# A fused attention and mixture-of-experts block on one core: the last attention pass in another order

## The chip, the cores and the metric

The kernel runs on one core of a Trainium2 chip. The metric is the device time of one execution in microseconds (us). Five engines work side by side: TensorE (PE, matmuls and transposes), VectorE (DVE), ScalarE (ACT), GpSimd (POOL, here the issuer of indirect DMAs) and SyncE (SP, the issuer of plain DMAs). Each executes its own instruction list strictly in the order in which it is written, and waits on semaphores that the others raise.

## The reference

```python
x = x + tanh(g_xattn[0]) * xattn(layernorm(x), ctx, ctx)      # 8 batches of (128, 256)
x = x + tanh(g_ffn[0]) * moe(layernorm(x))
# xattn: per batch 8 heads of 16 rows; q, k l2-normalised per head; softmax(5 * q.k) over 256 columns
# moe, on 1024 tokens of width 256, with 32 experts of hidden width 176:
scores = softmax(x2d @ wg_router.T); topk_w, topk_idx = top_k(scores, 6)
topk_w = topk_w / sum(topk_w)
pos = cumsum(one_hot(topk_idx.reshape(-1))) - 1               # place of a token in its expert's rows
xe[expert, pos] += x2d[token]                                 # where pos < 384
ye = (silu(xe @ w_gate) * (xe @ w_up)) @ w_down               # each expert
y = sum over the 6 of ye[expert, pos] * topk_w
sh = (silu(x2d @ ws_gate) * (x2d @ ws_up)) @ ws_down          # shared expert, hidden width 352
return y + sh
```

All in float32.

## The kernel before

A token tile is one batch: 128 tokens of width 256, so there are B = 8 of them, numbered 0 to 7. The work has three stages.

**Attention and routing (to about 83 us).** A software pipeline over t. In pass t, TensorE makes the scores of batch t and the weighted sums of batch t-1, and the second layernorm's output z of batch t-2 is transposed (`turn_z`, L368) and multiplied with the router's weights (`logits`, L377). VectorE finishes attention (`att_over_den`, `add_residual`), takes the statistics (`stats2`, `mean_var2`), normalises (`ln2`, L862), copies the transposed z (`copy_zT`), and picks the six best experts (`top_logit`, `top_six`, `pick_logits`, `neg_top_logit`, `chosen_experts`, `rank_base`). ScalarE gives the reciprocal of the softmax's sum (`inv_den`), the inverse standard deviation (`inv_std2`) and the exponentials of the logits (`exp_logits`, L656). One pass later come the token's rank in its expert (`positions` on TensorE, L383) and `slot_keys`, `top_keys`, `destinations`, `kept_exps`, `weight_sum`, `inv_weight_sum`, `weights` on VectorE, which I call the routing of a batch below. When both the destinations and the weights of a batch are there, GpSimd scatters its rows to the experts' rows in HBM with six indirect DMAs (`scatter`, L1192). Batch 7 is the last; its steps stand in pass t = B + 1 = 9.

**Shared expert (about 81 to 116 us).** For each batch b: `z_high` (ScalarE) and `z_low` (VectorE) split z in two parts, `sh_gate_up(b)` makes 12 matmuls, `sh_silu(b)` (L664) and `sh_hidden(b)` (L958) the hidden row, `sh_turn(b)` (L398) transposes it, `sh_hidden_high(b)` and `sh_hidden_low(b)` split it, `sh_down(b)` (L406) makes 9 matmuls, `sh_base(b)` adds the result to x. `sh_down(0)` stands behind `sh_turn(0)`, `sh_gate_up(2)`, `sh_turn(1)`, `positions(7)` and the counting of each expert's rows. `sh_gate_up(b)` goes to half b % 2 of a buffer. The sets of ScalarE's functions are loaded as tables: `Exp` and `Ln` share one set, `Silu` is in another. No load is written in the kernel beyond the first; each is put in where the function needs one.

**Experts (about 114 us to the end).** SP loads the experts' rows once all scatters have landed (L274), and 32 experts follow at about 4.2 us each, each with its three weight matrices.

The order of instructions is written out by hand on every engine; no planner is used. The steps that the change touches stand on TensorE in the loop at L447 to L480, on ScalarE at L697 to L739 and on VectorE at L999 to L1059. Around the change TensorE's order is:

```python
                if t == B + 1:
                    sh_gate_up(1)
                if t >= 2:
                    turn_z(t - 2)
```

and ScalarE's is `inv_std2(7)`, `sh_silu(0)`, `sh_silu(1)`, `z_high(2)`, `sh_hidden_high(0)`, `z_high(3)`, `exp_logits(7)`, `sh_silu(2)`.

Of the kernel before, what the change touches and what calls it, by code (L numbers as in the profile page):

```python
# [14 lines left out]
B, T = 8, 256  # L15
# [31 lines left out]
def flamingo_block_kernel(nc, x, ctx_kv, g_xattn, g_ffn, wg_router, w_gate, w_up, w_down,  # L47
# [4 lines left out]
    with ExitStack() as ctx:  # L52
# [261 lines left out]
        def _(pe):  # L314
# [62 lines left out]
            def logits(b):  # L377
                pe.wait_ge(s_zT, b + 1)
                for c in range(KC):
                    last = pe.matmul(logit_ps, zT[:, b, c, :], wrT[:, c, :], start=c == 0, stop=c == KC - 1)  # L380
                last.then_inc(s_lg, 1)
# [34 lines left out]
            def sh_gate_up(b):  # L416
                pe.wait_ge(s_zh, b + 1)
                pe.wait_ge(s_zl, b + 1)
                if b >= 2:
                    pe.wait_ge(s_h_s, b - 1)  # L420
                for k in range(2):
                    for c in range(KC):
                        x_hi, x_lo = (z_r[:, b % 2, part, c * P:(c + 1) * P] for part in range(2))
                        last = three_passes(score_ps[:, b % 2, k, 0:FS],
                                            (x_hi, wsgu_r[:, 0, k, c, :], x_lo, wsgu_r[:, 1, k, c, :]), c == 0, c == KC - 1)
                last.then_inc(s_shps, 1)
# [20 lines left out]
            for t in range(1, B + 2):  # L447
                if t < B:
                    scores(t, 0)
                if t == 2:  # L450
                    pe.wait_ge(s_setup, 2)
                    pe.wait_ge(s_wrT, 1)
                if 1 <= t <= B:
                    pv(t - 1, 0)
                if t + 2 < B:
                    sumsq(t + 2)
                if t + 1 < B:
                    turn_v(t + 1)
                if 1 <= t <= B:
                    pv(t - 1, 1)  # L460
                if t == B:
                    pv(t - 1, 2)
                    pv(t - 1, 3)
                if t == B + 1:
                    sh_gate_up(1)
                if t >= 2:
                    turn_z(t - 2)
                if t < B:
                    scores(t, 1)
                if t >= 2:  # L470
                    logits(t - 2)
                if 1 <= t < B:
                    pv(t - 1, 2)
                    pv(t - 1, 3)
                if t == B:
                    pe.wait_ge(s_wsh_lo, 4)
                    pe.wait_ge(s_p, 2 * B)
                    sh_gate_up(0)
                if 2 <= t <= B:
                    positions(t - 2)  # L480
# [122 lines left out]
        def _(act):  # L603
# [45 lines left out]
            def z_high(b):  # L649
                act.wait_ge(s_zT, b + 1)  # L650
                if b >= 2:
                    act.wait_ge(s_shps, b - 1)
                    act.wait_ge(s_zl, b - 1)
                act.copy(z_r[:, b % 2, 0, :], zT[:, b, :, :].rearrange("p c n -> p (c n)")).then_inc(s_zh, 1)

            def exp_logits(b):  # L656
                act.wait_ge(s_lg, b + 1)
                act.wait_ge(s_negm, b + 1)
                act.activation(ex[:, b, :], logit_ps, ACT.Exp, bias=negm[:, b:b + 1],
                               accum_out=esum[:, b:b + 1]).then_inc(s_ex, 1)  # L660
# [3 lines left out]
            def sh_silu(b):  # L664
                act.wait_ge(s_shps, b + 1)
                if b >= 2:
                    act.wait_ge(s_h_s, b - 1)
                act.activation(sgs[:, b % 2, :], score_ps[:, b % 2, 0, 0:FS], ACT.Silu).then_inc(s_sg_s, 1)
# [28 lines left out]
            for t in range(1, B + 2):  # L697
                if t >= 2:
                    inv_den(t - 2)
                if t >= 3:  # L700
                    exp_logits(t - 3)
                if t < B:
                    exp_scores(t, 0)
                if t >= 2:
                    inv_std2(t - 2)
                if t + 1 < B:
                    copy_v(t + 1)
                if t + 2 < B:
                    inv_norms(t + 2)
                if t < B:  # L710
                    exp_scores(t, 1)
                if t + 3 < B:
                    squares(t + 3)
                if t == B - 1:
                    z_high(0)
                    z_high(1)
            sh_silu(0)
            sh_silu(1)
            z_high(2)
# [7 lines left out]

            sh_hidden_high(0)
            z_high(3)
            exp_logits(B - 1)  # L730
            for b in range(2, B + 1):
                if b < B:
                    sh_silu(b)
# [60 lines left out]
        def _(dve):  # L794
# [36 lines left out]
            def live(b):  # L831
                return 0 <= b < B
# [19 lines left out]
            def stats2(b):  # L852
                if live(b):
                    dve.wait_ge(s_x2, b + 1)
                    dve.bn_stats(st2[:, b, :], x2[:, b, :]).then_inc(s_st2, 1)
# [50 lines left out]
            def kept_exps(b):  # L906
                if live(b):
                    dve.wait_ge(s_ex, b + 1)
                    dve.scalar_tensor_tensor(out=kept[:, b % 2, :], in0=ex[:, b, :], scalar=1.0, in1=chosen[:, b, :],
                                             op0=ALU.mult, op1=ALU.mult, accum_out=wsum[:, b:b + 1]).then_inc(s_kept, 1)  # L910

            def weight_sum(b):
                if live(b):
                    dve.wait_ge(s_kept, b + 1)
                    dve.scalar_tensor_tensor(out=wden[:, b:b + 1], in0=esum[:, b:b + 1], scalar=1e-20, in1=wsum[:, b:b + 1],
                                             op0=ALU.mult, op1=ALU.add).then_inc(s_wden, 1)

            def inv_weight_sum(b):
                if live(b):
                    dve.wait_ge(s_wden, b + 1)  # L920
                    dve.reciprocal(wrec[:, b:b + 1], wden[:, b:b + 1]).then_inc(s_wrec, 1)

            def weights(b):
                if live(b):
                    dve.wait_ge(s_wrec, b + 1)
                    dve.tensor_scalar(zrow[:, b, R_W:R_W + E], kept[:, b % 2, :], wrec[:, b:b + 1], tg[:, 1:2],
                                      ALU.mult, ALU.mult).then_inc(s_w, 1)
# [23 lines left out]
            def z_low(b):  # L951
                dve.wait_ge(s_zh, b + 1)
                if b >= 2:
                    dve.wait_ge(s_shps, b - 1)
                dve.tensor_tensor(z_r[:, b % 2, 1, :], zT[:, b, :, :].rearrange("p c n -> p (c n)"),
                                  z_r[:, b % 2, 0, :].bitcast(F32), ALU.subtract).then_inc(s_zl, 1)

            def sh_hidden(b):  # L958
                dve.wait_ge(s_sg_s, b + 1)
                if b >= 2:  # L960
                    dve.wait_ge(s_hps_s, b - 1)
                dve.tensor_tensor(hs[:, b % 2, :], score_ps[:, b % 2, 1, 0:FS], sgs[:, b % 2, :], ALU.mult).then_inc(s_h_s, 1)
# [33 lines left out]
            ln1_stats(3)  # L996
            normalise(1)
            dve.wait_ge(s_tg, 1)
            for t in range(B + 3):  # L999
                slot_keys(t - 3)  # L1000
                top_keys(t - 3)
                att_over_den(t - 2)
                destinations(t - 3)
                add_residual(t - 2)
                if t - 3 < B - 1:
                    kept_exps(t - 3)
                stats2(t - 2)
                if t - 3 < B - 1:
                    weight_sum(t - 3)
                mean_var2(t - 2)  # L1010
                if t - 3 < B - 1:
                    inv_weight_sum(t - 3)
                stats1(t + 4)
                if t - 3 < B - 1:
                    weights(t - 3)
                mean_var1(t + 4)
                ln2(t - 2)
                copy_zT(t - 2)
                if t == B + 1:
                    sh_hidden(0)  # L1020
                    z_low(2)
                ln1(t + 3)
                normalise(t + 2)
                top_logit(t - 2)
                top_six(t - 2)
                pick_logits(t - 2)
                neg_top_logit(t - 2)
                chosen_experts(t - 2)
                rank_base(t - 2)
                if t == B + 1:  # L1030
                    sh_hidden(1)
                if t == B - 1:
                    z_low(0)
                    z_low(1)
            dve.wait_ge(s_cnt, 1)
            dve.tensor_scalar(counts[:, :], pos_ps, -1.0, None, ALU.mult).then_inc(s_cnts, 1)
            dve.tensor_reduce(cmax[:, :], pos_ps, AX.X, ALU.min).then_inc(s_cmax, 1)
# [271 lines left out]
```

## Time and profile before

| What | Value |
|---|---|
| Median of 3 runs | 274.49 us (274.02 to 277.62) |
| The profiled execution's own time | 275.08 us |
| Its span | 273.2 us, 6752 instructions |
| PE matmul busy | 241.3 us (88%) |
| DVE busy | 209.4 us (77%) |
| ACT busy | 169.3 us (62%) |
| POOL busy | 171.4 us (63%) |
| Mean granted clock of TensorE | 0.961 of full speed |

Engine times are sums over the span. The profiled execution took 1.9 us more than its span, for what lies around it, and 0.59 us more than the median.

### The profile page before, as it was taken

What the parts mean: (1) busy time and instruction counts of PE and PEld (TensorE: products, weight loads), DVE (VectorE), ACT (ScalarE), POOL (GpSimd) and SP (SyncE); (2) the same over time, 40 slices, a digit from 0 to 9 for tenths busy, and PEclk for the clock granted to TensorE, in tenths of its full rate; (3) what the DMA queues carried; (4) which work ended last, traced back from release to release, by engine and by line L of the source; (5) the groups of instructions that cost most, each with busy time, mean ns of one, the idle gap of its engine ahead of it and who ended that gap; (6) DMA issues with size and microseconds to landing.
All of it is one profiled execution on the core that took longest, in us unless ns stands there. A gap on an engine that the chain in (4) does not pass through costs nothing.

```text
span 273.2 us, 6752 instructions
## 1 busy us (share of the span) xinstructions
PE 241.3 (88%) x2108; PEld 204.9 (75%) x2108; DVE 209.4 (77%) x605; ACT 169.3 (62%) x367; POOL 171.4 (63%) x146
## 2 busy tenths in 40 slices
PE   8779999999897799989999999999999999998200
PEld 6445555555556799879999999999999999997200
DVE  2539776764576565569999999999999999998244
ACT  4599889876644733366676767766677667774000
POOL 4336447777777771005758777687777888888800
PEclk9999999999999899999999999999999999999655
DMA  6999999833349986706999999999999995434477
GB/s 192 265 388 385 368 359 349 303 138 131 121 157 289 357 299 195 255 22 158 229 266 251 255 267 261 242 261 241 268 246 253 273 239 75 53 38 50 66 210 250
DMA packets 61108, 61.66 MB, mean 226 GB/s; under 512 B 6800, under 2 KB 59408, under 8 KB 61072
## 3 DMA queue, kind: packets, MB, share of 16 engines
q1 hardware_dynamic: 49264, 47.04, 54.6%
q0 software_dynamic: 11520, 14.18, 25.4%
q8 instruction: 18, 0.29, 0.4%
q14 instruction: 18, 0.15, 0.2%
q10 hardware_dynamic: 288, 0.00, 0.1%
HBM read 33.40 MB, written 29.88 MB: 232 GB/s over the span
## 4 chain that ended last, share of the span: by engine, by line
PE 78%; DVE 6%; ACT 5%; DMA 5%; issue 2%; SPq 1%; POOL 1%; POOLq 1%; DVEq 0%; ACTq 0%
PE score_ps L395 28%; PE bank L395 20%; PE bank L363 8%; PE score_ps L345 6%; PE score_ps L490 5%; PE bank L535 5%; ACT probs L633 3%; DMA acc<-probs,tok_a 2%; PE bank L321 2%; PE bank L380 1%; DMA arena<-in_ctx_dram 1%; DMA probs<-acc 1%; SPq L303 1%; PE bank L403 1%; PE bank L374 1%
## 5 line engine op out<-in xcount | busy, mean ns | idle before, releaser
L1228 POOL DMA_INDIRECT acc<-probs,tok_a x64 | 106.7, 1667 | 49.1 <-DVE tok_a L1106 23.1
L395 PE MATMUL score_ps<-parts_a 128*128 128x352 f32 x256 | 74.2, 333 | 0.4 <-issue 0.4
L395 PE MATMUL bank<-parts_a,parts_b 88*128 88x256 f32 x384 | 61.3, 296 | 1.1 <-DVE parts_b L1084 1.0
L1200 POOL DMA_INDIRECT slot_rows<-zrow,dest x48 | 47.9, 997 | 16.0 <-issue 13.9
L395 PEld LDWEIGHTS bank<-parts_a,parts_b 88*128 88x128 f32 x384 | 49.7, 190 | 1.6 <-issue 1.5
L395 PEld LDWEIGHTS score_ps<-parts_a 128*128 128x128 f32 x256 | 46.4, 188 | 0.6 <-issue 0.6
L395 PE MATMUL score_ps<-parts_a,parts_b 128*128 128x352 f32 x128 | 41.0, 320 | 0.0
L745 ACT ACTIVATE probs<-score_ps 128x176 f32<-128x176 f32 x64 | 20.3, 317 | 33.2 <-PE score_ps L395 33.2
L633 ACT ACTIVATE probs<-score_ps 128x2048 f32<-128x2048 f32 x16 | 30.0, 1876 | 9.9 <-PE score_ps L345 9.3
L1045 DVE TENSOR_TENSOR parts_a<-arena,parts_a 128x704 fp32r<-128x704 f32 x32 | 28.5, 892 | 4.5 <-ACT parts_a L725 0.8
L1099 DVE TENSOR_SCALAR probs<-bank,xs 128x256 f32<-128x256 f32 x64 | 30.4, 475 | 1.0 <-issue 0.6
L1084 DVE TENSOR_TENSOR parts_b<-bank,parts_b 88x256 fp32r<-88x256 f32 x64 | 26.4, 412 | 0.0
L757 ACT CAST parts_a<-score_ps 128x512 fp32r<-128x512 f32 x32 | 18.7, 585 | 12.3 <-PE score_ps L490 12.3
L725 ACT CAST parts_a<-arena 128x704 fp32r<-128x704 f32 x32 | 25.0, 782 | 0.0
L535 PE MATMUL bank<-cst,probs 128*88 128x128 f32 x128 | 24.6, 273 | 0.0
L395 PEld LDWEIGHTS score_ps<-parts_a,parts_b 128*128 128x128 f32 x128 | 24.3, 190 | 0.0
L751 ACT CAST parts_b<-bank 88x256 fp32r<-88x256 f32 x64 | 23.6, 368 | 0.1
L1051 DVE TENSOR_TENSOR parts_b<-score_ps,parts_a 128x512 fp32r<-128x512 f32 x32 | 21.7, 678 | 2.1 <-ACT parts_a L757 2.1
L1078 DVE TENSOR_TENSOR parts_a<-arena,parts_a 88x512 fp32r<-88x512 f32 x32 | 21.7, 678 | 0.2 <-ACT parts_a L762 0.2
L1090 DVE TENSOR_TENSOR probs<-score_ps,probs 128x176 f32<-128x176 f32 x64 | 21.2, 331 | 0.7 <-ACT probs L745 0.7
L345 PE MATMUL score_ps<-arena 32*128 32x256 f32 x256 | 18.3, 400 | 3.0 <-ACT probs L633 1.8
L490 PE MATMUL score_ps<-cst,xs 128*128 128x128 f32 x128 | 19.3, 273 | 0.7 <-issue 0.7
(117 smaller groups left out, 383.5 us busy)
## 6 DMA issues: line engine op xcount, KB each, us to landing
slot_rows<-empty SPq DMA_DIRECT2D x4, 2560.0 KB, 19.6
xs<-slot_rows SPq DMA_DIRECT2D x32, 320.0 KB, 4.1
arena<-in_L_ffn_w_gate_dram SPq DMA_DIRECT2D x32, 176.0 KB
arena<-in_L_ffn_w_up_dram SPq DMA_DIRECT2D x32, 176.0 KB
arena<-in_L_ffn_w_down_dram SPq DMA_DIRECT2D x32, 176.0 KB
acc<-zero_row SPq DMA_DIRECT2D x2, 1024.0 KB
xs<-in_x_dram SPq DMA_DIRECT2D x8, 128.0 KB, 3.2
arena<-in_ctx_dram SPq DMA_DIRECT2D x8, 128.0 KB, 3.4
```

The lines of the kernel that those rows point to most:

```text
L345: last = pe.matmul(pair_ps[:, i, c * T:(c + 1) * T], qkn[q, b % QK, 0, c * P:(c + 1) * P], qkn[q, b % QK, 1 + a, :], start=True, stop=True)
L395: mm = pe.matmul(ps, x_part, w_part, start=first and i == 0, stop=last and i == 2)
L490: last = pe.transpose(bank[par][:, k * P:(k + 1) * P], slot[:, r, t, c * P:(c + 1) * P], ident)
L535: last = pe.transpose(bank[4 + t][0:FH, c * P:(c + 1) * P], h[:, t, c * FH:(c + 1) * FH], ident)
L633: act.activation(probs[:, b % 2, a, :, :], pair_ps, ACT.Exp, scale=ALPHA * UNSHIFT * UNSHIFT).then_inc(s_p, 1)
L725: act.copy(wgu_r[:, par, 0, :, :], wgu[:, r, :, :]).then_inc(s_gh, 1)
L751: act.copy(hT_r[:, t, 0, :], bank[4 + t][0:FH, 0:2 * P]).then_inc(s_hTh[t], 1)
L1045: dve.tensor_tensor(wgu_r[:, par, 1, :, :], wgu[:, r, :, :], wgu_r[:, par, 0, :, :].bitcast(F32), ALU.subtract).then_inc(s_gl, 1)
L1084: dve.tensor_tensor(hT_r[:, t, 1, :], bank[4 + t][0:FH, 0:2 * P], hT_r[:, t, 0, :].bitcast(F32), ALU.subtract).then_inc(s_hTl[t], 1)
L1099: dve.tensor_scalar(ysc[:, e % YR, t, :], bank[6 + t][:, 0:T], slot_weight(e, r, t), None, ALU.mult).then_inc(s_ys[t], 1)
L1200: pool.indirect_dma_start(out=slot_dram[:, :], out_offset=bass.IndirectOffsetOnAxis(ap=dest[:, b, k:k + 1], axis=0), in_=zrow[:, b, :], in ...
L1228: pool.indirect_dma_start(out=acc_dram[r % 2][:, :], out_offset=bass.IndirectOffsetOnAxis(ap=tok_a[:, e % YR, t:t + 1], axis=0), in_=ysc[: ...
```

## The change

On TensorE `sh_gate_up(1)` moves behind `turn_z(7)` and `logits(7)`. On ScalarE `exp_logits(7)` moves from behind `z_high(3)` to ahead of `sh_silu(0)`. On VectorE the pass of batch 7 is written out: its attention end and `ln2(7)` come ahead of the routing of batch 6, whose `weights` come last, behind all of batch 7's expert choice; `sh_hidden(0)`, `z_low(2)` and `sh_hidden(1)` come behind that. The routing of batch 7 keeps its place among the steps that follow. No instruction is added or taken out by hand, and no DMA is moved in its queue.

```diff
@@ TensorE, pass t
-                if t == B + 1:
-                    sh_gate_up(1)
                 if t >= 2:
                     turn_z(t - 2)
                 if t < B:
                     scores(t, 1)
                 if t >= 2:
                     logits(t - 2)
+                if t == B + 1:
+                    sh_gate_up(1)
@@ ScalarE
+            exp_logits(B - 1)
             sh_silu(0)
             sh_silu(1)
             z_high(2)
...
             sh_hidden_high(0)
             z_high(3)
-            exp_logits(B - 1)
@@ VectorE
-            for t in range(B + 3):
+            for t in range(B + 1):
...
+            att_over_den(B - 1)
+            add_residual(B - 1)
+            stats2(B - 1)
+            mean_var2(B - 1)
+            ln2(B - 1)
+            slot_keys(B - 2)
+            top_keys(B - 2)
+            copy_zT(B - 1)
+            destinations(B - 2)
+            top_logit(B - 1)
+            top_six(B - 1)
+            pick_logits(B - 1)
+            neg_top_logit(B - 1)
+            chosen_experts(B - 1)
+            rank_base(B - 1)
+            kept_exps(B - 2)
+            weight_sum(B - 2)
+            inv_weight_sum(B - 2)
+            weights(B - 2)
+            sh_hidden(0)
+            z_low(2)
+            sh_hidden(1)
+            slot_keys(B - 1)
+            top_keys(B - 1)
+            destinations(B - 1)
```

## Rows read from the trace of the kernel before

**Rows 1.** Busy time by stretch; columns are start:end us, length, busy us, clock, DMA

```profile
84.90:88.00 3.10, 1.16 (x8) 0.80 (x8) 1.79 (x7) 2.89 (x6) 2.49 (x3) 0.99 1.05 333
88.00:91.20 3.20, 3.20 (x12) 3.16 (x13) 1.76 (x9) 2.31 (x6) 2.30 (x3) 0.50 1.07 371
...
94.00:116.00 22.00, 21.34 (x154) 20.68 (x154) 13.36 (x39) 7.13 (x22) 6.97 (x7) 1.00 0.77 258
```

**Rows 2.** Chain of waits, 78 to 96 us: start, duration, what

```profile
85.49 1.28 ACT L668
...
87.95 0.86 PE bank L403 x3
```

**Rows 3.** Timeline of ACT: start, duration, line, tiles, idle before and its releaser

```profile
79.83 0.42 ACT L641 ACTIVATE rden<-lnden 128x256 f32<-128x256 f32 x1
81.89 0.29 ACT L659 ACTIVATE ex<-bank,negm 128x32 f32<-128x32 f32 x1 [1.64 <-DVE negm L877]
...
86.79 0.82 ACT L668 ACTIVATE probs<-score_ps 128x352 f32<-128x352 f32 x2
...
89.71 1.28 ACT L659 ACT_TABLE_LOAD   x1
...
91.40 1.28 ACT L668 ACT_TABLE_LOAD   x1
...
97.32 0.47 ACT L668 ACTIVATE probs<-score_ps 128x352 f32<-128x352 f32 x1 [3.45 <-PE score_ps L395]
```

**Rows 4.** Timeline of DVE

```profile
81.64 0.15 DVE L877 TENSOR_SCALAR negm<-m 128x1 f32<-128x1 f32 x1
...
82.10 0.18 DVE L904 TENSOR_TENSOR rank<-chosen,cst 128x32 f32<-128x32 bf16 x1
82.97 0.19 DVE L936 SCALAR_TENSOR_TENSOR key<-bank,rank 128x32 f32<-128x32 f32 x1 [0.69 <-PE bank L390]
...
83.31 0.40 DVE L839 TENSOR_TENSOR att<-bank,rden 128x256 f32<-128x256 f32 x1
...
85.51 0.41 DVE L865 TENSOR_SCALAR zrow<-x,mv,rstd 128x256 f32<-128x256 f32 x1 [0.21 <-ACT rstd L647]
...
87.28 0.53 DVE L962 TENSOR_TENSOR probs<-score_ps,probs 128x352 f32<-128x352 f32 x1 [0.40 <-ACT probs L668]
87.93 0.43 DVE L955 TENSOR_TENSOR z_r<-zT,z_r 128x256 fp32r<-128x256 f32 x1
...
94.15 0.18 DVE L909 SCALAR_TENSOR_TENSOR kept<-ex,chosen 128x32 f32<-128x32 f32 x1
```

**Rows 5.** Timeline of PE

```profile
80.23 0.63 PE L380 MATMUL bank<-wrT,zT 128*128 128x32 f32 x4 [0.52 <-DVE zT L850]
...
85.98 0.44 PE L374 MATMUL bank<-cst,zrow 128*128 128x128 f32 x2 [1.03 <-DVE zrow L865]
86.93 0.63 PE L380 MATMUL bank<-wrT,zT 128*128 128x32 f32 x4 [0.52 <-DVE zT L850]
...
88.47 3.49 PE L395 MATMUL score_ps<-wsgu_r,z_r 128*128 128x352 f32 x12
...
94.04 1.31 PE L395 MATMUL bank<-wsd_r,parts_a 128*128 128x256 f32 x9 [1.21 <-DVE parts_a L970]
95.19 2.10 PE L395 MATMUL score_ps<-wsgu_r,z_r 128*128 128x352 f32 x12
...
113.92 0.60 PE L490 MATMUL score_ps<-cst,xs 128*128 128x128 f32 x4
```

**Rows 6.** Timeline of POOL, the scatters of batches 6 and 7

```profile
87.38 0.97 POOL L1200 DMA_INDIRECT slot_rows<-zrow,dest  x1 [0.30 <-issue]
...
95.94 0.97 POOL L1200 DMA_INDIRECT slot_rows<-zrow,dest  x1 [0.87 <-DVE zrow L926]
```

**Rows 7.** Timeline of SP, the loads of the experts' rows

```profile
104.95 4.38 SPq L236 DMA_DIRECT2D xs<-slot_rows  x8
```

**Rows 8.** Instructions that write or read xs, 95 to 118 us

```profile
DMA to landing us min/median/max: 3.0/5.8/7.3
```

More of the change, by code:

```diff
@@ L1004, in _ @@
                 add_residual(t - 2)
-                if t - 3 < B - 1:
-                    kept_exps(t - 3)
+                kept_exps(t - 3)
                 stats2(t - 2)
-                if t - 3 < B - 1:
-                    weight_sum(t - 3)
+                weight_sum(t - 3)
                 mean_var2(t - 2)
-                if t - 3 < B - 1:
-                    inv_weight_sum(t - 3)
+                inv_weight_sum(t - 3)
                 stats1(t + 4)
-                if t - 3 < B - 1:
-                    weights(t - 3)
+                weights(t - 3)
                 mean_var1(t + 4)
@@ L1018, in _ @@
                 copy_zT(t - 2)
-                if t == B + 1:
-                    sh_hidden(0)
-                    z_low(2)
                 ln1(t + 3)
@@ L1029, in _ @@
                 rank_base(t - 2)
-                if t == B + 1:
-                    sh_hidden(1)
                 if t == B - 1:
```

## Prediction

> **What bounds the kernel now.** I read the busy time by stretch first. From 94 to 116 us, the steady part of the shared expert, PE is busy 21.34 of 22.00 us at the full clock [rows 1]; the reader should see that nothing there can absorb a delay, nor be shortened by ScalarE or VectorE. The experts behind it come after it in PE's order. So the change matters by one number: how much earlier or later PE can start `sh_down(0)`, now 94.04 [rows 5], from where the rest runs at PE's own pace. Ahead of that PE is idle often: 1.16 of 3.10 us busy from 84.9 to 88.0 [rows 1].
>
> Next, the chain of waits through that gap. It passes a table load on ScalarE at 85.49 (1.28 us), the first Silu and the transposes of `sh_turn(0)` at 87.95 [rows 2]. The first Silu's input is finished by about 82.8, before PE goes on; what holds the Silu back is its place behind `inv_std2(7)`, which releases `ln2(7)` at 85.51, and then the load [rows 2, 4]. After `sh_turn(0)` come `sh_gate_up(2)`, `sh_turn(1)`, the positions of batch 7, the counts, and `sh_down(0)`. Last, the timelines: who waits for whom on each engine around these steps.
>
> **The change, part by part.**
>
> *Layernorm of batch 7 ahead of the routing of batch 6 (VectorE).* Now `att_over_den(7)` starts at 83.31, behind `slot_keys(6)`, which sat idle for PE until 82.97. Its own input, rden, was there at 79.83 + 0.42 = 80.25 [rows 3, 4]. In the new order it starts as `rank_base(6)` ends: 82.10 + 0.18, less 0.09 by which independent instructions overlap here (`top_keys(6)` to `att`), is 82.19. Gain 1.12. The steps from there to `ln2(7)` keep their order and waits; two small routing steps no longer stand between, but each step waits for the one before anyway, so I count 1.11 and nothing more. `ln2(7)` starts at 84.40 instead of 85.51.
>
> *`sh_gate_up(1)` behind `turn_z(7)` and `logits(7)` (PE).* `turn_z(7)` starts 0.47 behind `ln2(7)` (85.51 to 85.98), so at 84.87, and `logits(7)` 0.95 later (85.98 to 86.93), at 85.82 [rows 4, 5]. PE now stands idle from 82.95 to 84.87 where it did `sh_gate_up(1)`; what is queued behind that wait is `sh_gate_up(1)` itself, from 86.29 to 88.4 by the 2.10 of its like [rows 5]. `sh_silu(1)` wants it only at 89.5 (below), so I cost the move at nothing; the cover is 1.1 us. In a low-clock stretch it would take up to 3.49 [rows 5] and end at 89.8: 0.3 lost.
>
> *`exp_logits(7)` ahead of the first Silu (ScalarE).* It waits for negm(7). For batch 6 negm ended at 81.64 + 0.15 = 81.79, 1.56 behind the start of its logits at 80.23; so now 85.82 + 1.56 = 87.38. The Exp starts 0.10 later (81.79 to 81.89): 87.48 [rows 3 to 5]. Between the end of the load ahead of `exp_logits(7)` (89.71 + 1.28 = 90.99) and the next load at 91.40 lie 0.41 for the Exp and the read of its sum; so the Silu's load starts at 87.89. It is 1.28 long, and the Silu comes 1.30 behind its start (85.49 to 86.79): 89.19. Silu(0) was at 86.79 [rows 2, 3]. **It is 2.40 later.** Queued behind the waiting Exp are both Silus, `z_high(2)` and `sh_hidden_high(0)`.
>
> Could the load be hidden under the wait? The load at 91.40 began while `sh_gate_up(2)`, the input of its Silu, was still running (to 88.47 + 3.49 = 91.96) [rows 3, 5]: a load goes ahead of its own Silu's wait. But it can't go ahead of the Exp, which needs the other set and stands before it. So the Silu load is now at the end of the chain layernorm, transpose, logits, negm, Exp.
>
> *Behind the Silu.* `sh_hidden(0)` 0.49 after it, `sh_turn(0)` 1.16 after it (86.79 to 87.95), z_low(2) 1.14 after it, `sh_gate_up(2)` 1.68 after it (to 88.47) [rows 2 to 5]: 89.68, 90.35, 90.33 and 90.87. VectorE must be free then: `rank_base(7)` starts 0.46 behind negm's start (81.64 to 82.10), so 87.69, `kept_exps(6)` 0.10 later, and its routing takes 0.92 from there (94.15 to 95.94 - 0.87) [rows 4, 6], to 88.7. It is, by 1.0 us.
>
> *Two table loads fall away.* Silu, Exp, Silu becomes Exp, Silu: the loads at 89.71 and 91.40 go, 2.56 us of ScalarE. I cost this at nothing on the path: behind the first Silu after them ScalarE is idle 3.45 us, waiting for PE [rows 3], and PE's `sh_down(0)` waited for VectorE [rows 5]. The loads were covered by PE's work.
> The Trainium skill (ScalarE: Activation LUTs, What ACT_TABLE_LOAD costs) prices every switch at about 2.66 us, a load of 1283 ns and a drain of 1380 ns. The load agrees; no drain shows, since the Silu starts 1.30 behind the load's start [rows 2, 3]. By that page the two would free 5.3 us of ScalarE, on an engine that is off the path either way.
>
> *Routing of batch 6 later (VectorE, then GpSimd).* Its weights are ready at 88.7, and GpSimd takes 0.87 to start after such a wait: 89.6 instead of 87.38 [rows 6]. Queued behind are the scatters of batches 6 and 7. Batch 7 starts at 95.94 now, waiting for weights(7), which stand behind the same `sh_down(0)` chain and move by 2.4 too; batch 6's delay of 2.2 thus ends before batch 7 starts. SP's loads of the experts' rows (104.95 now, issued when all scatters have landed) move to 107.4; the slowest landing is 7.3 after issue [rows 7, 8], so 114.7 at most. The first is wanted by `turn_slots(0)`, 113.92 + 2.4 = 116.3 [rows 5]. Cost nothing; cover 1.6 us. SP's weight loads keep their place and their trigger.
>
> **The sum.** Path: silu(0) +2.40, `sh_turn(0)`, `sh_gate_up(2)` and `sh_down(0)` the same, nothing given back: about **+2.4 us**. Bounds: the chain can't be faster than logits to negm of batch 6 (no slack was in it), and the wakings and overlaps taken from single rows may be off by 0.2 each way, so +2.2 to +2.7 with the 0.3 of `sh_gate_up(1)`.
> One term is not in the code. From 88.0 to 91.2 the granted clock was 0.50, the lower level of 1.2 GHz, after the stretch of 84.9 to 88.0 in which PE was idle nearly two thirds of the time [rows 1]. `sh_gate_up(2)` took 3.49 there against 2.10 [rows 5]: 1.39. The new order has two idle stretches, 82.95 to 84.87 and 88.4 to 90.35. The term stays (0), goes (-1.4) or comes twice (+1.4).
> Against the profiled execution the sum gives 275.08 + 2.4 = 277.5. That one stands 0.59 above the median and holds the low stretch; I don't know how many of the other runs do. Taking the same mix for both kernels, the median goes from 274.49 to **276.9**.
>
> **The rivals.**
> 1. *The clock stays up for `sh_gate_up(2)`.* The low stretch falls away, or begins after the first idle stretch and falls on `sh_gate_up(1)`, where cover hides it. For: that first gap of 1.9 us comes earlier. Against: the second gap lies right ahead of `sh_gate_up(2)`. +2.4 - 1.4 = +1.0: 275.5.
> 2. *A second low stretch on the path*, +2.4 + 1.4: 278.3. For: more idle time of PE in all. Against: after 92 PE was idle too and the clock was at 1.00 in the stretch behind it [rows 1].
> 3. *Not slower: the two table loads pay in full.* Place: ScalarE between `z_high(3)` and `sh_silu(2)`. If the next PE step had really waited for ScalarE there, 2.56 comes off and 2.40 goes on: -0.2, 274.3. It decides if anything ahead of `sh_down(0)` waits for a result of ScalarE later than 89.7. Against it stands 3.45 us of idle ScalarE behind the load [rows 3]; for it, only that a wait for several semaphores is put down to one.
> The Trainium skill (ScalarE: Activation LUTs, Table sets: the hidden batching unit) says to batch calls by set, all of one before the other; this change does just that, and by its price of a switch this rival would give -2.9.
> 4. *The rows arrive late.* If GpSimd's delays add up rather than overlap (+2.2 and +2.4 = 4.6), SP's loads come at 109.6, the slowest lands at 116.9 and PE waits 0.6: 277.5.
>
> **How the numbers follow.** Forecast 0.45; clock stays up 0.30; second stretch 0.10; loads pay 0.08; rows late 0.03; 0.04 for a change that does nothing measurable. The range 275.0 to 278.5 takes in the first two with the uncertainty of ±0.3 and of the mix of clocks, and most of the second stretch; about 0.15 is left out. A measurement here tells about 2% from no change, or 5.5 us. No case reaches that; the loose run of 277.62 before says how one may come near. Faster 0.01, within 0.96, slower 0.03.
>
> **What the profile of the changed kernel would show.** One table load between 84 and 98 us instead of three, at about 87.9; `ln2(7)` at 84.4, Exp(7) at 87.5, Silu(0) at 89.2, `sh_turn(0)` at 90.35, `sh_down(0)` at 96.4 with a low stretch or 95.0 without; the scatter of batch 6 at 89.6, SP's loads at 107.4 or 106; from 96.4 on the same rhythm. The prediction is wrong if `sh_down(0)` starts before 94.5, or if it starts late and the end does not move with it.

## The result and the profile after

The changed kernel took 279.26 us (median of 20 runs, 276.18 to 282.95), the kernel before 275.91 us in its 20 runs beside them (272.97 to 280.75). The ratio, taken over undisturbed runs, is 1.0115 with a 95% interval of 1.0082 to 1.0148: **slower by 0.8 to 1.5%, some 3.2 us**. The forecast was slower by 2.4 us and 276.9 us, with a range of 275.0 to 278.5. Direction and mechanism came out; the time lies 0.8 us above the range.

The profiled execution took 276.18 us (span 274.3), 1.1 us more than that of before. Timelines of the changed kernel, in the order PE, ACT, DVE, POOL, SP; columns as in the rows of before:

```profile
84.91 0.44 PE L374 MATMUL bank<-cst,zrow 128*128 128x128 f32 x2 [1.97 <-DVE zrow L865]
85.86 0.63 PE L380 MATMUL bank<-wrT,zT 128*128 128x32 f32 x4 [0.52 <-DVE zT L850]
86.33 3.32 PE L395 MATMUL score_ps<-wsgu_r,z_r 128*128 128x352 f32 x12
90.53 0.52 PE L403 MATMUL bank<-cst,probs 128*128 128x128 f32 x3 [0.89 <-DVE probs L962]
91.03 2.17 PE L395 MATMUL score_ps<-wsgu_r,z_r 128*128 128x352 f32 x12
...
95.30 1.32 PE L395 MATMUL bank<-wsd_r,parts_a 128*128 128x256 f32 x9 [1.23 <-DVE parts_a L970]
```

```profile
87.68 0.29 ACT L659 ACTIVATE ex<-bank,negm 128x32 f32<-128x32 f32 x1 [3.27 <-DVE negm L877]
87.86 0.19 ACT L659 ACTIVATION_READ_ACCUMULATOR ex<-bank,negm 128x1 f32 x1
88.07 1.28 ACT L668 ACT_TABLE_LOAD   x1
89.37 0.82 ACT L668 ACTIVATE probs<-score_ps 128x352 f32<-128x352 f32 x2
```

```profile
82.23 0.42 DVE L839 TENSOR_TENSOR att<-bank,rden 128x256 f32<-128x256 f32 x1
...
84.44 0.41 DVE L865 TENSOR_SCALAR zrow<-x,mv,rstd 128x256 f32<-128x256 f32 x1 [0.60 <-ACT rstd L647]
...
86.77 0.33 DVE L882 COPY top<-m 128x6 f32<-128x6 f32 x1
...
87.43 0.15 DVE L877 TENSOR_SCALAR negm<-m 128x1 f32<-128x1 f32 x1
```

```profile
89.60 0.97 POOL L1217 DMA_INDIRECT slot_rows<-zrow,dest  x1 [2.50 <-DVE zrow L926]
```

```profile
106.22 3.97 SPq L236 DMA_DIRECT2D xs<-slot_rows  x8
```

Against [rows 2 to 5] the reader sees the chain move as one piece. `ln2(7)` is earlier by 1.07 (85.51 to 84.44), but Silu(0) is later by 2.58 (86.79 to 89.37), since it stands behind negm, Exp and the one table load left. `sh_turn(0)` is later by 2.58, `sh_gate_up(2)` by 2.56. Then 1.3 us come back: `sh_gate_up(2)` took 2.17 here and 3.49 before, so `sh_down(0)` moved only from 94.04 to 95.30. The low clock had fallen on `sh_gate_up(1)` (3.32 instead of 2.16), where nobody waited. PE's last matmuls moved by 1.29 (252.64 to 253.93), as `sh_down(0)` did (1.26), and the execution by 1.1. This one execution is the first rival to the letter; but the measured difference over many runs is three times as large, and that is what the experiments had to explain.

### The profile page after: what moved, and what is told of

Read it like the earlier page. It is cut to its first block, busy times and chain, and to the rows that moved or that the text cites. A ratio compares the mean times of both kernels' runs of the same rounds, so it can differ in the third digit from the quotient of the medians.

```text
span 274.3 us, 6750 instructions
## 1 busy us (share of the span) xinstructions
PE 240.7 (88%) x2108; PEld 204.1 (74%) x2108; DVE 209.7 (76%) x605; ACT 166.8 (61%) x365; POOL 171.2 (62%) x146
## 4 chain that ended last, share of the span: by engine, by line
PE 77%; DVE 7%; ACT 5%; DMA 4%; issue 2%; SPq 1%; POOL 1%; POOLq 1%; DVEq 0%; ACTq 0%
PE score_ps L395 27%; PE bank L395 20%; PE bank L363 8%; PE score_ps L345 6%; PE score_ps L490 5%; PE bank L535 5%; ACT probs L633 3%; DMA acc<-probs,tok_a 2%; PE bank L321 2%; PE bank L380 1%; DMA arena<-in_ctx_dram 1%; PE bank L374 1%; SPq L303 1%; DMA probs<-acc 1%; DVE arena L813 1%
```

## The experiments

Every kernel ran in five rounds beside the kernel before on its chip. Beside the time I use one more number that each run lists, its mean granted clock: (1 - clock) x span is the full-clock time lost to the low clock over the whole run, "clock loss" below. It counts idle engine time too, also what lies behind PE's last matmul, so only its differences between kernels speak, and only as means over many runs. Two of the 75 runs of the kernel before in these sessions took 484.86 and 486.13 us, with a listed clock of 1.00; nothing here explains them, and the means below leave them out.

### The changed kernel twice more

> The changed kernel once more, beside the others on one chip. Theory P (path and clock): the chain layernorm, logits, negm, Exp, table load, Silu puts sh_turn(0) 2.6 us later, and the low clock comes more often over the two idle stretches of PE ahead of sh_turn(0), so the mean is 2.5 to 4 us above before (ratio 1.009 to 1.015), with the single run anywhere from +1.1 to +6. Rival N (noise alone): only the chain counts and the clock treats both kernels alike; ratio 1.009.

> The changed kernel a third time, beside the next two on one chip. Both theories: 277 to 281 us; what it is for is its difference to the two that fill one idle stretch each.

Measured: 280.12 us (279.27 to 281.79, 6 runs), ratio 1.0183 (1.0122 to 1.0244); and on another chip 280.74 (276.57 to 283.48, 6 runs), ratio 1.0105 (0.9989 to 1.022). The mean clock loss was 14.0 and 12.9 us, in the first 20 runs 12.6; of the kernel before in the same sessions 11.0 each. Busy time by stretch (start:end, length, then PE, PEld, DVE, ACT, POOL busy, clock, DMA share, GB/s) of the profiled execution of the first, and its `sh_gate_up(1)`, `sh_gate_up(2)` and `sh_down(0)`:

```profile
84.90:88.00 3.10, 2.58 (x11) 2.35 (x11) 1.68 (x11) 0.21 (x2) 1.74 (x2) 0.52 1.09 367
88.00:91.20 3.20, 3.00 (x12) 2.47 (x10) 1.27 (x7) 2.63 (x6) 1.18 (x2) 0.50 1.03 338
91.20:95.50 4.30, 4.02 (x15) 3.70 (x14) 0.86 (x2) 0.88 (x4) 3.38 (x4) 0.52 1.01 308
```

```profile
86.58 3.87 PE L395 MATMUL score_ps<-wsgu_r,z_r 128*128 128x352 f32 x12
...
91.80 3.75 PE L395 MATMUL score_ps<-wsgu_r,z_r 128*128 128x352 f32 x12 [0.28 <-issue]
...
97.64 1.31 PE L395 MATMUL bank<-wsd_r,parts_a 128*128 128x256 f32 x9 [1.21 <-DVE parts_a L970]
```

Its Silu(1), which the first set's profile shows without a wait:

```profile
90.49 0.46 ACT L668 ACTIVATE probs<-score_ps 128x352 f32<-128x352 f32 x1 [0.54 <-PE score_ps L395]
```

The same code, with the clock at its lower level of 1.2 GHz for 10 us on end: `sh_down(0)` at 97.64 instead of 95.30. Here ScalarE did wait for `sh_gate_up(1)`, 0.54 us, and `sh_gate_up(2)` came 0.77 later than in the first profile (91.80 for 91.03). In the third set's profile the low clock begins later and hits `sh_gate_up(2)` alone:

```profile
86.32 2.16 PE L395 MATMUL score_ps<-wsgu_r,z_r 128*128 128x352 f32 x12
...
91.03 3.72 PE L395 MATMUL score_ps<-wsgu_r,z_r 128*128 128x352 f32 x12
```

Three profiles of one program, and `sh_down(0)` at 95.3, 97.6 and 96.8.

### sh_gate_up(1) put back

```diff
                 if t == B:
                     pv(t - 1, 2)
                     pv(t - 1, 3)
+                if t == B + 1:
+                    sh_gate_up(1)
                 if t >= 2:
                     turn_z(t - 2)
```

and its two lines behind `logits` taken out.

> Changed kernel, with sh_gate_up(1) alone put back ahead of turn_z(7). The chain through the Silu does not hold it, so with equal clock both theories give the time of the changed kernel: sh_turn(0) at 90.5 again. Theory P: PE now has one idle stretch, 84.9 to 90.5 but for 1 us of transposes and logits, ahead of sh_gate_up(2), so the low clock falls on sh_gate_up(2) in nearly every run: +1.4 on the changed kernel where that one escaped it, 278 us and more in the median, sh_down(0) near 96.7. Rival N: within 0.3 us of the changed kernel.

Measured: 279.54 us (277.58 to 283.55, 6 runs), ratio 1.0128 (1.0053 to 1.0203), against 280.12 of the changed kernel on the same chip. In its profile:

```profile
90.36 0.87 PE L403 MATMUL bank<-cst,probs 128*128 128x128 f32 x3 [4.03 <-DVE probs L962]
90.88 3.87 PE L395 MATMUL score_ps<-wsgu_r,z_r 128*128 128x352 f32 x12
```

The order on PE costs nothing in itself, as the prediction had it: `sh_turn(0)` stays at 90.4, against 90.53 in the first profile of the changed kernel. After 4.03 us of idleness `sh_gate_up(2)` runs low, and the time is above 278 as the first theory said. But it is not above the changed kernel, whose runs had lost more than I took for it, so this run doesn't part the two theories by its time.

### PE's idle stretches filled

After, and before likewise with 2 and 1 in place of 4 and 4:

```diff
+            def fill(i, n):
+                for _ in range(n):
+                    pe.matmul(bank[i][:, 0:T], zero_row[:, 0:P], zero_row[:, :], start=True, stop=True)
...
+                if t == B + 1:
+                    pe.wait_ge(s_lnden, B - 1)
+                    pe.wait_ge(s_att, B - 1)
+                    fill(4, 4)
                 if t >= 2:
                     turn_z(t - 2)
...
+            fill(4, 4)
             sh_turn(0)
```

Four such matmuls took 1.89 to 1.97 us in the traces.

> Changed kernel, with 4 matmuls of zeros (256 columns, some 0.43 us each) for PE in each of its two idle stretches, ahead of turn_z(7) and ahead of sh_turn(0). Their result goes to a bank that nobody reads. Theory P: the clock stays at its upper level from 80 to 95 us, the chain stays, so the time is 1 to 1.5 us below the changed kernel's mean and stands at before + 1 to + 2.5, and the runs lie closer together. Rival N: no difference to the changed kernel, or slower by what the extra matmuls hold up.

> Kernel before, with 2 such matmuls of zeros ahead of turn_z(7) and 1 ahead of sh_turn(0). Theory P: the low stretch at 88 to 91 us goes, sh_gate_up(2) takes 2.1 instead of 3.5, so up to 1.4 us faster than before in the runs that had it, 0.5 to 1.4 in the mean. Rival N: same as before.

Measured, on one chip: after_warm 276.95 us (275.12 to 283.67, 12 runs), ratio 1.0014 (0.997 to 1.0059); before_warm 274.28 us (272.53 to 278.68, 12 runs), ratio 0.9943 (0.9896 to 0.9989). The mean clock loss is 9.3 and 9.5 us, equal. The stretch 88.0 to 91.2 and `sh_down(0)`, first of after_warm, then of before_warm:

```profile
88.00:91.20 3.20, 2.94 (x15) 2.17 (x14) 1.88 (x6) 2.63 (x5) 1.36 (x2) 1.00 1.07 347
...
95.24 1.31 PE L395 MATMUL bank<-wsd_r,parts_a 128*128 128x256 f32 x9 [1.22 <-DVE parts_a L980]
```

```profile
88.00:91.20 3.20, 3.02 (x21) 2.67 (x20) 1.92 (x10) 2.64 (x7) 2.38 (x3) 1.00 1.09 356
...
92.78 1.31 PE L395 MATMUL bank<-wsd_r,parts_a 128*128 128x256 f32 x9 [1.21 <-DVE parts_a L980]
```

**In the traces this pair settles the path.** With the clock at 1.00 in both, `sh_down(0)` differs by 2.46 us and PE's last matmuls by 2.51 (below): that is the change of order alone. The times say the same, less sharply: the medians differ by 2.67 us, the ratios by 0.7% or 2.0 us, and the intervals of the two ratios are half a per cent wide to each side. By the medians the filling gave the kernel before 2.5 us and the changed kernel 3.2 on the same chip (276.81 and 280.12); for the kernel before the ratio says 1.6 and the profiles 1.26 (94.04 to 92.78), so the 2.5 has some of the runs' spread in it.

The runs lie no closer together, though; that part of the expectation failed. The traces show where a spread comes from that the low clock ahead of `sh_down(0)` doesn't explain. PE's last matmuls and the last indirect DMA by which GpSimd adds the experts' results, of the kernel before, after_warm and before_warm:

```profile
252.64 1.66 PE L395 MATMUL bank<-parts_a,parts_b 88*128 88x256 f32 x12 [0.97 <-DVE parts_b L1084]
257.64 1.54 POOL L1228 DMA_INDIRECT acc<-probs,tok_a  x1 [0.30 <-issue]
```

```profile
253.86 1.66 PE L395 MATMUL bank<-parts_a,parts_b 88*128 88x256 f32 x12 [0.96 <-DVE parts_b L1111]
260.72 1.54 POOL L1255 DMA_INDIRECT acc<-probs,tok_a  x1 [0.30 <-issue]
```

```profile
251.35 1.67 PE L395 MATMUL bank<-parts_a,parts_b 88*128 88x256 f32 x12 [0.96 <-DVE parts_b L1094]
260.07 1.54 POOL L1238 DMA_INDIRECT acc<-probs,tok_a  x1 [0.30 <-issue]
```

GpSimd's last call starts 3.3, 5.2 and 7.0 us behind the end of PE's last matmul, and the time follows it: before_warm's profiled execution took 277.77 us and after_warm's 278.38, only 0.6 apart, with PE 2.5 apart. In all fourteen profiles the lag is one of these three, one call (1.54 and 0.30 of idleness) apart; what puts GpSimd a call or two behind in an execution is not shown. So a single execution's time can be 3.7 us off while everything up to PE's end is as it should be.

### One idle stretch filled

The changed kernel with the filling ahead of `turn_z(7)` alone, and ahead of `sh_turn(0)` alone.

> Changed kernel with PE's first idle stretch alone (ahead of turn_z(7)) filled with 4 matmuls of zeros. Theory P1 (either idle stretch brings the low clock by itself): the second one still lies ahead of sh_gate_up(2), which runs low in part of the runs; 278 us, between after_warm (277.0) and the changed kernel (280.1). Rival P2 (only both together bring it): as after_warm, 277, sh_gate_up(2) at 2.2 us in the profile.

> Changed kernel with the second idle stretch alone (ahead of sh_turn(0)) filled. Theory P1: the low clock comes in part of the runs after the first idle stretch, falls on sh_gate_up(1) and on the filling itself, which then takes 3.4 instead of 1.9 us and holds sh_turn(0) up by 1 to 2 us; 277.5 to 279 us. Rival P2: as after_warm, 277.

Measured, beside the third set of the changed kernel (280.74): the first stretch filled 280.32 (277.59 to 283.3, 6 runs), clock loss 12.0; the second filled 279.22 (276.0 to 283.08, 6 runs), clock loss 11.7. Their `sh_gate_up(2)`:

```profile
91.07 3.42 PE L395 MATMUL score_ps<-wsgu_r,z_r 128*128 128x352 f32 x12
```

```profile
90.83 2.18 PE L395 MATMUL score_ps<-wsgu_r,z_r 128*128 128x352 f32 x12
```

In that execution the second idle stretch by itself brought the low clock onto `sh_gate_up(2)`: the rival P2 falls. For the first stretch by itself it stays open: the profiled execution shows no low clock, while the clock loss lies above the 9.3 of the kernel with both filled. With six runs each the times don't tell more.

### Exp(7) put back

The changed kernel, with `exp_logits(B - 1)` behind `z_high(3)` again, and PE's idle stretches filled with 4 and 2.

> Changed kernel with exp_logits(7) alone put back behind z_high(3), and matmuls of zeros in PE's idle stretches (4 and 2) so that the clock is out of the comparison. It parts the lost 2.5 us between ScalarE's order and VectorE's. Theory P: the Silu load no longer waits for the logits, silu(0) starts at 85.7; then sh_hidden(0), which stands behind weights(6) on VectorE, holds: 88.6, sh_turn(0) 89.3, sh_down(0) about 93.8, so some 1.2 us slower than before_warm (274.3) and 1.4 us faster than after_warm (277.0): 275.5. Rival S (ScalarE's order is all of it): 274.3 or less.

Measured: 275.93 us (274.62 to 278.32, 12 runs), ratio 1.0024 (0.9982 to 1.0066). Silu(0), `sh_hidden(0)` behind `weights(6)`, `sh_turn(0)` and `sh_down(0)`:

```profile
85.58 0.46 ACT L678 ACTIVATE probs<-score_ps 128x352 f32<-128x352 f32 x1
```

```profile
88.30 0.30 DVE L936 TENSOR_SCALAR zrow<-kept,wrec,tg 128x32 f32<-128x32 f32 x1
88.51 0.52 DVE L972 TENSOR_TENSOR probs<-score_ps,probs 128x352 f32<-128x352 f32 x1
```

```profile
89.08 0.55 PE L403 MATMUL bank<-cst,probs 128*128 128x128 f32 x3
...
93.98 1.31 PE L395 MATMUL bank<-wsd_r,parts_a 128*128 128x256 f32 x9 [1.21 <-DVE parts_a L980]
```

`sh_down(0)` stands between 92.78 (before_warm) and 95.24 (after_warm). So by the traces ScalarE's order costs 1.3 us, and VectorE's place for `sh_hidden(0)` would cost 1.2 on its own, the layernorm's gain already taken off. The times don't show the first: the ratio is that of after_warm (1.0024 and 1.0014), though the medians differ by 1.0. Putting back one of the two is not enough: in the changed kernel the second loss is hidden under the first.

### More table loads

```diff
             exp_logits(B - 1)
+            act.activation(junk[:, 0:1], ln_eps[:, :], ACT.Silu)
+            act.activation(junk[:, 1:2], ln_eps[:, :], ACT.Exp)
```

> before_warm with two more switches of the table set behind exp_logits(7): a Silu and an Exp on one column whose results nobody reads, so 2.57 us of loads and 0.6 us of functions more on ScalarE between z_high(3) and sh_silu(2). Theory P: covered by PE's work; the time of before_warm, within 0.5 us. Rival L (the loads that the change removed were worth their duration): 2.5 to 3 us slower than before_warm.

Measured: 275.39 us (274.4 to 281.17, 12 runs), ratio 0.9983 (0.9947 to 1.0019), 1.1 above before_warm's 274.28 (on another chip). Silu(2) and the transposes that need it:

```profile
95.23 0.47 ACT L679 ACTIVATE probs<-score_ps 128x352 f32<-128x352 f32 x1
```

```profile
96.31 0.55 PE L404 MATMUL bank<-cst,probs 128*128 128x128 f32 x3 [0.43 <-DVE probs L975]
```

Neither theory: 3.0 us more on ScalarE made PE wait. The medians say 1.1 us for it, the traces 1.5: from `sh_down(0)` (92.64) to PE's last matmuls (252.67) it is 160.0 us, where before_warm has 158.6. So ScalarE's slack there is 3.0 - 1.5 = 1.5 us by the traces, 1.9 by the medians. It was positive, hence the two loads that the change removed bought nothing. But "off the path either way" was too wide: one switch fewer was free, two more were not.

### The layernorm first, and nothing else

VectorE's order of the changed kernel, except that `sh_hidden(0)` and `z_low(2)` stand right behind `copy_zT(7)` and `sh_hidden(1)` behind `rank_base(7)`; PE and ScalarE as before. The second kernel adds `sh_hidden_low(0)` ahead of `slot_keys(7)` and one matmul of zeros ahead of `sh_turn(0)`.

> Only the layernorm of batch 7 comes ahead of batch 6's routing on VectorE; sh_hidden(0), z_low(2), sh_hidden(1), sh_gate_up(1) and exp_logits(7) keep the places of the kernel before. Theory P: silu(0) at 85.7 instead of 86.8, sh_turn(0) 86.9 instead of 87.95, so 1.0 us faster than before with the same clock, and a little more since PE idles less: ratio 0.994 to 0.997. Rival V: the routing of batch 6 behind the expert choice of batch 7 delays VectorE ahead of slot_keys(7), nothing is left: ratio 1.00.

> z_first, with sh_hidden_low(0) moved ahead of slot_keys(7), and one matmul of zeros ahead of sh_turn(0) (4 times 256 columns are not needed, since PE has no longer gap). Theory P: sh_down(0) waits for the counts and no more, near 91.6 against 92.8 in before_warm, so 1.2 us faster than before_warm: 273.1 in the median, ratio to before 0.988 to 0.991. Rival V: VectorE is busy up to there, slot_keys(7) comes later by the 0.6 of sh_hidden_low(0), and the move gives nothing over z_first.

Measured: z_first 273.52 us (272.4 to 277.63, 12 runs), **ratio 0.9912 (0.9871 to 0.9954)**; the second 273.53 us (271.25 to 275.98, 12 runs), ratio 0.9913 (0.9872 to 0.9953). `sh_gate_up(2)` and `sh_down(0)` of z_first, then `sh_down(0)` of the second:

```profile
87.70 2.18 PE L395 MATMUL score_ps<-wsgu_r,z_r 128*128 128x352 f32 x12
...
91.96 1.31 PE L395 MATMUL bank<-wsd_r,parts_a 128*128 128x256 f32 x9 [1.21 <-DVE parts_a L970]
```

```profile
91.00 1.33 PE L395 MATMUL bank<-wsd_r,parts_a 128*128 128x256 f32 x9 [0.41 <-DVE cmax L1060]
```

So the layernorm ahead of the routing was a good move, spoilt by what came with it. It gives more than its 1.0 us: `sh_down(0)` is earlier by 2.08 (94.04 to 91.96), and `sh_gate_up(2)` ran at the full clock, 2.18 instead of 3.49. PE has no long idle stretch left, and the clock loss is 9.3, as with filling, without any. In the second, PE now waits 0.41 for the counts where it waited 1.21; the step is visible in the trace, but the medians don't part from z_first's.

### The routing of batch 6 woven into the waits

```diff
             mean_var2(B - 1)
-            ln2(B - 1)
             slot_keys(B - 2)
+            kept_exps(B - 2)
             top_keys(B - 2)
+            weight_sum(B - 2)
+            ln2(B - 1)
+            inv_weight_sum(B - 2)
+            destinations(B - 2)
+            weights(B - 2)
             copy_zT(B - 1)
```

The later places of these steps are taken out.

> z_first_low_warm with the routing of batch 6 woven into the waits of batch 7's layernorm on VectorE (slot_keys, kept_exps, top_keys, weight_sum in the 0.6 us in which ln2(7) waits for rstd, the rest between ln2(7) and copy_zT(7)), and away from the place behind sh_hidden(1). Theory P: ln2(7) is later by 0.2 us at most, the scatter of batch 6 starts at 87.4 as before instead of 90.6, SP's loads of the rows at about 102.5 instead of 107.4; sh_down(0) at 90.8 to 91.0. PE sets the time, so 273 us, as z_first_low_warm or 0.2 less. Rival G (the rows' late arrival had begun to count there): 1 us less or more than z_first_low_warm.

Measured: 273.42 us (271.57 to 278.07, 12 runs), ratio 0.9913 (0.9868 to 0.9958), the same as the two above. SP's loads of the rows, first of z_first_low_warm, then of the woven kernel:

```profile
107.35 4.53 SPq L236 DMA_DIRECT2D xs<-slot_rows  x8
```

```profile
105.17 4.45 SPq L236 DMA_DIRECT2D xs<-slot_rows  x8
```

The rows come 2.2 us earlier (I had expected nearly 5, having left out that the last scatter must land), and the time doesn't change. From `sh_down(0)` to PE's last matmuls it is 158.6 us in all three, as in the kernel before, so PE waited for no rows: late scatters did not count in any of these kernels. The three are faster than both kernels by 0.9% and, by 0.9913 / 1.0115, 2%; the woven one leaves the rows the most room.

## Why the prediction was right and wrong

- **Path, right, a little small.** Forecast +2.40 at Silu(0), 2.58 in the profile; 2.46 at `sh_down(0)` with the clock out of it, and 2.67 in the median. The 0.18 is VectorE's: copying the top six took 0.33 instead of the 0.17 common before. Nothing was given back: from `sh_down(0)` to PE's last matmuls it is 158.5 to 158.6 us in every profile but two, before and after. One of the two is more_loads_warm (160.0); in the other, after_fill1 (160.1), the low clock came again on `sh_gate_up(3)`, 3.41 us for 2.10.
- **The end, overlooked.** That the rest runs at PE's own pace held for PE. The execution ends with GpSimd, 3.3 to 7.0 us behind it, and no term of the sum had that.
- **Cover, right but for the low clock.** At the full clock `sh_gate_up(1)` behind the logits cost nothing, and in the first profile not even at the low one (86.33 + 3.32 = 89.65, when Silu(1) started at about 89.7). In the second set's profile it did: 3.87 us long, it held Silu(1) up by 0.54. The prediction had 0.3 for that. The scatter of batch 6 started at 89.60 as forecast, SP's loads at 106.22 (106), and the woven kernel shows that this room was not used up.
- **Table loads, right for the change.** They went and brought nothing; rival 3 did not come true. ScalarE's slack of 1.5 to 1.9 us is measured.
- **The failed step: the last one of the sum, "Taking the same mix for both kernels, the median goes from 274.49 to 276.9".** 276.9 missed 279.26 by 2.4 us, in two parts.
    - The base, 1.4 us of it. 274.49 is a median of three. In 20 runs the median was 275.91, and 276.3 to 276.8 in the later sessions; the range allowed 0.3 for what a profiled execution holds by chance, while runs of the kernel before span nearly 8 us.
    - The difference, 0.95: the medians lie 3.35 us apart for a forecast of 2.40. I listed the clock as a term of 0, -1.4 or +1.4 and took 0, though I had just counted two idle stretches of 1.9 us where there had been one gap broken by work. The clock loss over all runs was 12.6 to 14.0 us after against 11.0 to 11.2 before, and equal when the gaps were filled. Of the 3.35 us 2.5 to 2.7 are the path by the filled pair (2.0 by its ratios), and I put the remaining 0.6 to 1.2 down to the clock. That share is argued and not shown by the times: the interval of the ratio, 2.3 to 4.1 us, still holds the forecast.

    Either part alone would have stayed in the range: 2.40 on 275.91 is 278.3, and 3.35 on 274.49 is 277.8.
- **Resolution, too wide.** The prediction wrote that a measurement here tells about 2% from no change. Twenty runs of each told 1.15%.
- **Rivals.** The single profile was rival 1 (+1.1 for +1.0), the second profile rival 2 in size (`sh_down(0)` +3.6 for +3.8). Each of them is one draw of the clock on top of the same 2.5 us of path, so that the first fitted a rival is luck and says nothing of the median.

## What to carry to other kernels

A function of another table set on ScalarE is a gate. Its load ran ahead of its own wait here (at 91.40 in the kernel before, its input finished at 91.96), but not past a call of the old set (at 88.07 in the changed kernel, behind the Exp of 87.68). So don't put such a call, with a long chain behind it, ahead of the first function that PE needs. When a reordering opens idle time on PE ahead of a block of matmuls, count the low clock as part of its price, and compare once with the gaps filled to part order from clock. Before reading a profiled execution's time, see which engine ends it, and how far behind the others. Of a change in several moves, try the one with the gain alone: here it was worth -0.9%, the whole +1.2%.

## What the runs showed of the hardware

I had not expected one program to show the low clock in three different places: on `sh_gate_up(1)` alone, on `sh_gate_up(2)` alone (3.72 instead of 2.17), and on both (3.87 and 3.75), with the same idle stretch of 1.96 to 1.97 us ahead of `turn_z(7)`. Three matmuls of zeros in the gaps, 1.7 us of work that nobody reads, made the kernel before faster by 0.1 to 1.0% (ratio 0.9943, 0.9896 to 0.9989). And the last of GpSimd's indirect DMAs started 3.3, 5.2 or 7.0 us behind the end of PE's last matmul in the fourteen profiles, in steps of one call.
